# A linear-attention block on eight cores: context copied for two images at a time, a division moved behind the low parts

**Profiler page.** How to read it: one execution, slowest core, us unless ns; L and a number is a source line. 1 busy time by engine, 2 the same in 40 slices (tenths; PEclk the granted TensorE clock), 3 DMA queues, 4 the chain that set the end, 5 groups by cost and what they waited for, 6 DMA issues and landing times.

```text
span 83.3 us, 1984 instructions; the slowest of 8 cores (81.7 to 83.3 us)
## 1 busy us (share of the span) xinstructions
PE 74.8 (90%) x790; PEld 67.2 (81%) x790; DVE 46.6 (56%) x127; ACT 36.8 (44%) x92; POOL 24.9 (30%) x60
## 2 busy tenths in 40 slices
PE   2999925998999999999989999979999999999960
PEld 2999915887788676778877998859999979999950
DVE  4860486072884789297699945684832945100040
ACT  0500060329597346796388237176293133534000
POOL 5988089507795008404000600030000040000000
PEclk9999999999999999999999999999999999999999
DMA  0989999940027556766420000000000000200003
GB/s 6 253 205 276 320 289 300 250 161 11 12 52 174 129 119 140 164 143 151 102 55 0 8 0 0 0 0 8 0 0 0 0 0 8 94 0 0 0 2 110
DMA packets 3291, 7.38 MB, mean 89 GB/s; under 512 B 929, under 2 KB 1362, under 8 KB 3282
## 3 DMA queue, kind: packets, MB, share of 16 engines
q1 hardware_dynamic: 3136, 7.22, 32.5%
q10 hardware_dynamic: 146, 0.03, 0.2%
HBM read 3.92 MB, written 0.43 MB: 52 GB/s over the span
## 4 chain that ended last, share of the span: by engine, by line
PE 65%; DMA 12%; DVE 8%; ACT 7%; SPq 3%; issue 2%; DVEq 0%
DMA second<-x_second 12%; PE banks L1031 11%; PE banks L1016 9%; PE banks L959 7%; PE banks L887 6%; DVE bounds L634 4%; PE banks L856 4%; PE banks L946 4%; PE banks L895 4%; PE banks L980 4%; PE banks L815 3%; ACT context L468 2%; PE banks L832 2%; PE banks L929 2%; PE banks L916 2%
## 5 line engine op out<-in xcount | busy, mean ns | idle before, releaser
L634 DVE TENSOR_REDUCE bounds<-banks 91x12 f32<-91x768 f32 (+1 forms) x12 | 10.9, 949 | 3.3 <-PE banks L887 3.2
L325 POOL TENSOR_TENSOR rstd<-var_eps,pow_tile 128x1 f32<-128x1 f32 (+2 forms) x6 | 4.0, 678 | 23.4 <-DVE var_eps L586 23.4
L688 DVE TENSOR_TENSOR h<-banks,h 128x384 f32<-128x384 f32 (+2 forms) x7 | 2.9, 439 | 11.2 <-PE banks L1031 8.9
L1016 PE MATMUL banks<-qk_hi,up_hi 128*128 128x256 f32 (+1 forms) x36 | 8.9, 319 | 0.0
L812 PE MATMUL banks<-qk_lo 128*128 128x256 f32 x28 | 6.1, 377 | 1.5 <-DVE qk_lo L711 1.5
L461 ACT ACTIVATE qp<-banks 128x272 f32<-128x272 f32 x12 | 4.1, 399 | 7.1 <-PE banks L930 7.1
L959 PEld LDWEIGHTS banks<-context,qp 128*68 128x68 f32 x96 | 6.3, 142 | 0.9 <-issue 0.8
L959 PE MATMUL banks<-context,qp 128*68 128x34 f32 x96 | 6.3, 227 | 0.5 <-ACT context L468 0.5
L812 PEld LDWEIGHTS banks<-qk_lo 128*128 128x128 f32 x28 | 5.2, 268 | 1.5 <-DVE qk_lo L711 1.5
L1031 PE MATMUL banks<-w_sb,front 128*128 128x192 f32 x36 | 6.3, 326 | 0.0
L887 PE MATMUL banks<-proj,qk 32*91 32x128 f32 (+1 forms) x144 | 5.4, 279 | 0.7 <-ACT qk L433 0.3
(11 more groups left out here) (115 smaller groups left out, 168.4 us busy)
## 6 DMA issues: line engine op xcount, KB each, us to landing
stack<-qk_hi SPq DMA_DIRECT2D x16, 102.0 KB, 2.2
front<-front_x SPq DMA_DIRECT2D x3, 368.0 KB, 5.2
stack<-qk_lo SPq DMA_DIRECT2D x8, 102.0 KB, 2.2
up_raw<-w_t SPq DMA_DIRECT2D x1, 768.0 KB, 13.2
w_sb<-w SPq DMA_DIRECT2D x1, 576.0 KB, 10.8
w_raw<-w_qk SPq DMA_DIRECT2D x1, 384.0 KB, 8.3
second<-x_second SPq DMA_DIRECT2D x1, 384.0 KB, 10.2
w_raw<-w_vo SPq DMA_DIRECT2D x1, 384.0 KB, 11.1
```

The lines of the kernel that those rows point to most:

```text
L325: nc.gpsimd.tensor_tensor(rstd[n][:, at], var_eps[n][:, at], pow_tile[:, at], ALU.pow).then_inc(rstd_ready, 1)
L634: nc.vector.tensor_reduce(bounds[g][0:rows, t, s * QUAD:s * QUAD + HEADS].rearrange("p (a h) -> p a h", a=2), banks[0:rows, 2 * s:2 * s + ...
L1016: last = nc.tensor.matmul(banks[:, UP_BANKS[g][c % ahead], 0:FFN_TOKENS[g]], wt, x, start=(n == 0), stop=(n == 4))
```

**Timings so far.**

| what | value |
|---|---|
| median of 3 runs | 84.94 us (84.31 to 85.0) |
| profiled execution: its own time, span of its slowest core | 85.06 us, 83.3 us |
| spans of the 8 cores | 81.7 to 83.3 us |
| granted TensorE clock | 1.0 on seven cores, 0.997 on one |
| busy: PE, PEld, DVE, ACT, POOL | 90%, 81%, 56%, 44%, 30% of the span |
| chain that ended last | PE 65%, DMA 12%, DVE 8%, ACT 7% |
| ACT `context` L468 on that chain | 2% |
| second division of group 1 (L670, L672) | from 59.79 to 60.68 us |

**Reference program.**

```python
h = concat([patches(x) @ W + b, txt], axis=1)          # 64 images, 36 + 32 = 68 tokens, 192 wide
n = layernorm(h)
q, k, v = heads(n @ Wq), heads(n @ Wk), heads(n @ Wv)  # 12 heads of 16
qp = exp(q' proj - diag - max over features) + 1e-4     # 64 features
kp = exp(k' proj - diag - max over tokens and features) + 1e-4
ctx = sum over tokens of kp * v
d_inv = 1 / (qp . sum over tokens of kp)
h = h + ((qp . ctx) * d_inv) @ Wo
h = h + gelu(layernorm(h) @ W1.T + b1) @ W2             # hidden width 768
```

**Patch.**

`copy_context` copies two images and one half of the heads at a time, four copies instead of two. `attend` waits for those copies alone that hold its two images, and `transpose_o` waits for all four. In group 1 VectorE makes the low parts of the transposed tokens ahead of its first division instead of behind it. `keep_clock` runs two products instead of three. The functions `divide`, `transposed_lo` and `keep_clock` themselves are as they were.

```diff
             def copy_context(g):
 
                 act.wait_ge(ctx_mm[g], 1)
-                for r in range(2):
-                    rows, cols = slice(r * FEAT, (r + 1) * FEAT), slice(r * VW, (r + 1) * VW)
-                    nc.scalar.activation(
-                        context[g][rows, :, :, cols],
-                        banks[rows, FOUR[g][2], 0:G * PAIRS * VW].rearrange("p (q b c) -> p b q c", b=G, q=PAIRS),
-                        ACT.Copy).then_inc(ctx_ready[g], 1)
+                for n in range(2):
+                    images = slice(2 * n, 2 * n + 2)
+                    for r in range(2):
+                        rows, cols = slice(r * FEAT, (r + 1) * FEAT), slice(r * VW, (r + 1) * VW)
+                        sums = banks[rows, FOUR[g][2], 0:G * PAIRS * VW].rearrange("p (q b c) -> p b q c", b=G, q=PAIRS)
+                        nc.scalar.activation(context[g][rows, images, :, cols], sums[:, images], ACT.Copy).then_inc(ctx_ready[g], 1)
...
             norm(FFN_BATCH, h1)
+            transposed_lo(1, 0, xt2, FOUR[0][2], FOUR[0][3])
             divide(1, 0)
-            transposed_lo(1, 0, xt2, FOUR[0][2], FOUR[0][3])
             divide(1, 1)
...
             def attend(g, n):
                 pe.wait_ge(qp_ready[g], PAIRS)
-                pe.wait_ge(ctx_ready[g], 2)
+                pe.wait_ge(ctx_ready[g], 2 * n + 2)
...
             def transpose_o(g):
 
-                pe.wait_ge(ctx_ready[g], 2)
+                pe.wait_ge(ctx_ready[g], 4)
                 pe.wait_ge(attn_ready[g], 2)
...
-            keep_clock(3, 6)
+            keep_clock(2, 6)
             pe.wait_ge(qp_exp[1], PAIRS)
             attend(1, 0)
```

**After the run.** The kernel now needs 0.74% more time.

| | before | after |
|---|---|---|
| median | 84.53 us (84.22 to 85.05, 22 runs) | 85.29 us (84.86 to 87.59, 22 runs) |
| ratio after to before, 95% interval | | 1.0074, 1.0053 to 1.0095 |
| spans of the 8 cores in the profiled execution | 81.7 to 83.3 us | 82.7 to 83.2 us |
| granted TensorE clock in it | 0.997 to 1.0 | 1.0 on all cores |

The kernel became 0.7% slower, 0.63 us of 84.53. The ratio leaves out four executions of the kernel after, of 87.2 to 87.6 us, in which one or two cores had a granted clock of 0.96; there were 16 such in 58 executions of the four kernels with two unread products and halved copies in group 1, and none in 69 of the two kernels with three products and whole copies, and no run here shows which of the two goes with them.

The account below looks back on a forecast made before the run. TensorE, busy for 90% of the span, was taken to carry the chain of waits. 0.25 us in group 0 plus 0.35 at the moved division gave 0.6 us on 84.94, so 85.5 us, between 84.8 and 86.2.

Parts of the forecast that it names:

- Four copies in group 0 lengthen the path: Group 0, before group 1's first key exponential: four context copies take 1.32 us instead of 1.08, about 0.25 us added.
- the copy of 204 elements: ScalarE's context copies: one of 204 elements estimated at 0.33 us, by the slope from 0.54 (408) and 0.37 (256).
- The earlier half gains 0.2 us at attend of group 1 and not 0.4: Group 1: half the context is ready after 0.66 instead of 1.08 us, but VectorE's last qp limits the gain.
- The unread product that was left out returns nothing: TensorE before attend of group 1: the dropped product ran during the wait there, so leaving it out saves nothing.
- The moved division makes TensorE wait: Group 1: divisions end near 61.1, TensorE starts transposing at about 61.2 instead of 60.86, +0.35 us, swallowing attend's gain.
- From there to the end TensorE works without a gap: From group 1's transposes to the end: the +0.35 us delay passes through in full.
- The way by which the time would have fallen: Strongest faster case: half's lead carries through attend and transposes, divisions stay hidden, group 0 costs nothing; saves 0.4 us, 84.5 us.

**Why the prediction was right, and where its terms were off.**

The changed kernel took 1.0074 times as long as before, 0.63 us of 84.53, and the loss has two causes, both isolated on the chip. In group 1 the first division was put behind two low parts that have to wait for the high parts, so both divisions end late and TensorE waits 0.37 us for the second one: this order alone, on the kernel before, took 1.0038 of the time (1.0017 to 1.0059) and lengthened the way to the end (from the first context copy of group 0 to the last additions) by 0.46 us. In group 0 four context copies hold up the key exponential that TensorE waits for: with two copies put back there, in the otherwise changed kernel, that way became 0.38 us shorter and the ratio fell to 1.0009 (0.9983 to 1.0036). Against both stands 0.21 us from the earlier half of the context in group 1.

The prediction added 0.25 us in group 0 to 0.35 us net in group 1 and so expected 0.6 us. Its 85.5 us started from 84.94, the median of three runs; over 22 runs the kernel before took 84.53, so the differences are what compares.

- **Four copies in group 0 lengthen the path, because nobody needs the first half there and the key exponential stands behind them.** Right in mechanism, too small in size: 0.25 us was forecast and 0.38 measured. TensorE's wait for that exponential went from 0.16 to 0.54 us. The term that was mis-sized is the copy of 204 elements: the estimate was 0.33 us including the gap. The trace has 0.34 us for it and a further 0.02 to 0.03 us between two, so that four take 1.44 us and not 1.32. The estimate was not even what its line gives: through 0.54 us for 408 elements and 0.37 for 256 it comes to 0.31 for 204, so 1.25 us for four and a term of 0.17. The slip brought the forecast nearer to the result.

By the Trainium skill, "ScalarE: Activation LUTs", section "What ACT_TABLE_LOAD costs", an activation with immediate scale and bias costs 186 ns and 0.833 ns for each element: an estimated 0.356 us for 204 elements and 0.526 for 408. The traces have 0.342 and 0.520, within 0.02 us of both. They agree in the point that counts here: two copies of 204 take 0.16 us more than one of 408, so an instruction cut in two pays a fixed part twice.

- **The earlier half gains 0.2 us at attend of group 1 and not 0.4, since the last `qp` comes then.** Right. With nothing left of the change but the halved copies of group 1 and the unread product that is gone, attend began 1.01 us after the first copy instead of 1.22, with VectorE's `qp` as its releaser, although two of the four copies were done after about 0.7 us. The next bound may be near: in the changed kernel ScalarE is busy with a table load of 1.28 us and a small activation behind the copies until 57.46, and its first high part starts at 57.54. Before, it sat idle for 0.67 us ahead of that high part.
- **The unread product that was left out returns nothing, as TensorE stood in a wait there.** The two that are left ended 0.49 us before attend of group 1 began (54.39 + 0.62 = 55.01, against 55.50 in the changed kernel). A third would add about 0.2 us, by the 0.80 us that three took before, and still end in that wait. No run took it away by itself, so this is read from the trace and not shown by a run, and what it does to the granted clock stays open.
- **The moved division makes TensorE wait.** Right: VectorE sat idle 1.69 us before the low part in the changed kernel, the divisions came one after the other at 58.86 and 59.67, and the wait of 0.37 us ahead of the transposes appeared. From the first copy of group 1 to those transposes it was 5.88 us before and 6.21 after (medians of the eight cores), the gain at attend included: +0.33 where +0.35 was forecast. With the division put back in the otherwise changed kernel the stretch from attend to the transposes fell from 5.20 to 4.65 us, and the ratio to 1.0008 (0.9987 to 1.0028).
- **From there to the end TensorE works without a gap, so this passes through.** This step missed by 0.09 us. From the transposes to the last additions it was 19.12 us before and 19.03 after. The place is ScalarE's copy of the transposed result. With the division put back in the changed kernel, ScalarE still had the second gelu in hand when the transposes began: its copies started 0.58 us after them (60.83 - 60.25) and right behind the gelu. In the changed kernel ScalarE was idle for 0.33 us and began 0.47 us after them (61.17 - 60.70). About 0.1 us of the delay thus fell into a wait that had been there. The forecast overlooked that the path leaves TensorE there: it passes through the high and the low part of the result before the projection (L980), which waits for all six low parts (L681). Two lines of the kernel before and two of the kernel after:

```profile
61.98 1.16 DVE L681 TENSOR_TENSOR ot<-banks,ot 128x128 fp32r<-128x128 f32 x6 [1.30 <-ACT ot L478]
63.25 0.19 PEld L980 LDWEIGHTS banks<-w_hi,ot 128*128 128x128 f32 x1
...
61.73 1.17 DVE L681 TENSOR_TENSOR ot<-banks,ot 128x128 fp32r<-128x128 f32 x6 [1.18 <-ACT ot L478]
63.01 0.19 PEld L980 LDWEIGHTS banks<-w_hi,ot 128*128 128x128 f32 x1
```

The projection's first weights are loaded 0.11 us after the last low part in both kernels, 2.39 us after the start of the transposes before (63.25 - 60.86) and 2.31 after (63.01 - 60.70); that is where the 0.09 us went.

So the sum of 0.6 us was near to the 0.63 measured partly by luck. Two misses cancel: 0.13 us too little in group 0, and about 0.1 us too much behind the moved division. And with the copy sized by its own line the sum would have been 0.17 + 0.35 = 0.52 us.

The way by which the time would have fallen, 0.4 us of lead with divisions hidden behind the up products and no cost in group 0, failed at all of its conditions: the lead is 0.2 us, in the changed order the divisions are not hidden, and group 0 costs 0.38 us. Even without the moved division and without the copies in group 0, the kernel took 0.9985 (0.9957 to 1.0012) of the time before, which the time alone does not tell from no change.

**What to carry to other kernels.**

Before an instruction is cut so that a consumer can start on the first half, look at every place that the cut reaches: where nobody waits for the half, it only adds the fixed cost and the gap of each further instruction, here 0.38 us on the path for two of them, and where somebody does, the next condition (here the last `qp`) caps the gain. In a program that an engine runs in order, work whose input is ready belongs in the wait for input that is not: moving a ready division of 0.9 us behind a step that waits for another engine turned free idle time into 0.46 us of path. Where the front of a kernel varies by more than the effect, compare a stretch between two events on all cores.

**What the runs showed of the hardware.**

The context copies did not overlap with each other: in the chain of the kernel after each one starts 0.02 to 0.03 us after the one before has ended (42.10 + 0.34 = 42.44, then 42.47), and with two copies of 0.52 us it was the same (1.06 for both). Other pairs of ScalarE instructions in these kernels do overlap, by about 0.1 us. The timeline of the kernel after:

```profile
57.54 0.38 ACT L427 ACTIVATE qk_hi<-banks 128x256 fp32r<-128x256 f32 x1
57.82 0.36 ACT L429 ACTIVATE qk_hi<-banks 64x256 fp32r<-64x256 f32 x1
```

The second starts at 57.82, while the first ends at 57.92; two key exponentials with a mean of 0.81 us took 1.51 together. With a gap of 0.02 us in place of an overlap of 0.1, each further context copy costs an estimated 0.12 us more on the path; for two further ones that is 0.24 of the 0.38 us. The same section of "ScalarE: Activation LUTs" in the Trainium skill has back-to-back activations overlap by about 93 ns; that holds for the pair above and not for the context copies. Why they differ, no run here shows.
